# Spreading expert weights and output biases in batches of four 32-row groups, with four banks in the ring

**Profiler page.** The page is one execution under the profiler, slowest core; times in us unless marked ns, Lnnn a source line. Parts: engine busy times, 40 slices in busy tenths (PEclk is TensorE's granted clock), DMA queues, the critical chain, the costliest instruction groups (busy, mean ns, idle before and its releaser), DMA issues.

```text
span 936.2 us, 12385 instructions; the slowest of 8 cores (929.6 to 936.2 us)
## 1 busy us (share of the span) xinstructions
PE 890.8 (95%) x4212; PEld 403.9 (43%) x4297; DVE 409.5 (44%) x656; ACT 261.5 (28%) x389; POOL 230.6 (25%) x203
## 2 busy tenths in 40 slices
PE   2699998999999999999999999999999999999997
PEld 0244443444444344444444444444444444444443
DVE  1333322313322536726725653672672565353263
ACT  2567331331111531330412313133041231311200
POOL 1001000000000562425508225252540822520000
PEclk9799998999999999999999999999999999999999
DMA  9579999124624000130040022013004002001002
GB/s 171 87 127 138 168 212 170 23 46 78 103 60 165 1 1 0 46 135 1 1 180 1 1 90 90 1 46 135 1 1 181 1 1 91 1 1 55 36 1 90
DMA packets 10892, 64.08 MB, mean 68 GB/s; under 512 B 2512, under 2 KB 2896, under 8 KB 7248
## 3 DMA queue, kind: packets, MB, share of 16 engines
q0 software_dynamic: 3456, 27.99, 18.2%
q1 hardware_dynamic: 7376, 35.31, 10.1%
HBM read 74.50 MB, written 16.78 MB: 97 GB/s over the span
## 4 chain that ended last, share of the span: by engine, by line
PE 90%; DMA 5%; DVE 2%; ACT 1%; issue 1%; DVEq 0%; ACTq 0%; POOLq 0%
PE pb L426 23%; PE pb L460 23%; PE pb L340 17%; PE pb L474 12%; PE pb L294 4%; DMA WQb<-WQ 4%; PE pb L276 3%; DMA x<-xT 2%; PE pb L470 2%; PE pb L466 1%; PE pb L442 1%; PE pb L436 1%; ACT xsq L796 1%; PE pb L481 1%; DVE cumS L685 1%
## 5 line engine op out<-in xcount | busy, mean ns | idle before, releaser
L891 ACT ACTIVATE hsb<-pb,r1bS 128x512 bf16<-128x512 f32 x128 | 87.8, 687 | 228.5 <-PE pb L426 224.6
L460 PE MATMUL pb<-yn,R1Tb 128*128 128x512 bf16 x500 | 120.3, 379 | 2.4 <-DVE cumS L685 1.7
L426 PE MATMUL pb<-yn,AhF 128*128 128x512 bf16 x501 | 119.9, 379 | 2.0 <-DVE R1Tb L592 1.1
L474 PE MATMUL pb<-P,UO 128*128 128x512 bf16 x501 | 119.2, 379 | 0.4
L426 PE MATMUL pb<-yn,AhI 128*128 128x512 bf16 x502 | 114.0, 379 | 0.5
L1005 POOL TENSOR_TENSOR yn<-ybuf,accM 128x512 bf16<-128x512 f32 x56 | 69.0, 1270 | 156.3 <-ACT accM L911 156.3
L674 DVE TENSOR_TENSOR_SCAN cumS<-onesCol,carry,pb 128x512 f32<-128x512 f32 x56 | 71.6, 1279 | 79.6 <-PE pb L460 79.6
L460 PEld LDWEIGHTS pb<-yn,R1Tb 128*128 128x128 bf16 x512 | 49.8, 99 | 60.9 <-issue 3.1
L474 PEld LDWEIGHTS pb<-P,UO 128*128 128x128 bf16 x512 | 50.1, 98 | 60.2
L426 PEld LDWEIGHTS pb<-yn,AhF 128*128 128x128 bf16 x512 | 49.3, 98 | 61.3 <-issue 2.9
L426 PEld LDWEIGHTS pb<-yn,AhI 128*128 128x128 bf16 x512 | 49.4, 98 | 60.3 <-issue 2.0
(11 more groups left out here) (178 smaller groups left out, 943.5 us busy)
## 6 DMA issues: line engine op xcount, KB each, us to landing
ybuf<-xT SPq DMA_DIRECT2D x8, 2048.0 KB, 8.6
outT<-ybuf SPq DMA_DIRECT2D x32, 512.0 KB, 2.6
x<-xT POOLq DMA_DIRECT2D x8, 1024.0 KB, 12.2
Ub<-U POOLq DMA_DIRECT2D x1, 2048.0 KB, 22.4
WOTb<-WOT POOLq DMA_DIRECT2D x1, 2048.0 KB, 34.1
R1Tb<-R1T POOLq DMA_DIRECT2D x1, 2048.0 KB, 46.4
WQb<-WQ POOLq DMA_DIRECT2D x1, 2048.0 KB, 34.2
WINTb<-WINT POOLq DMA_DIRECT2D x1, 2048.0 KB, 21.9
```

The costliest lines, as they stand in the source:

```text
L426: i = e.matmul(bank[n % 2], w[:, c * D + jc * 128:c * D + (jc + 1) * 128], rch(yn[s % 2], c), start=(c == 0), stop=(c == NCH - 1))
L460: i = e.matmul(bank[k], w[:, c * KR + (kc % 4) * 128:c * KR + (kc % 4 + 1) * 128], rch(yn[s % 2], c), start=(c == 0), stop=(c == NCH - 1))
L474: i = e.matmul(bank[k], UO[:, kc * D + dc * 128:kc * D + (dc + 1) * 128], rch(P2, kc), start=False, stop=(kc == NCH - 1))
L891: e.activation(hsb[n % 6], bank[n % 2], AF.Gelu, bias=r1bS[:, k % 8:k % 8 + 1]).then_inc(S["gelu"], 1)
```

**Old kernel.**

| | before |
|---|---|
| time, median of 3 runs | 937.08 us (936.71 to 937.49) |
| time of the profiled execution | 937.98 us |
| its span, slowest core (core 6) | 936.2 us |
| the eight cores | 929.6 to 936.2 us |
| PE busy | 890.8 us, 95% |
| DVE busy | 409.5 us, 44% |
| ACT busy | 261.5 us, 28% |
| POOL busy | 230.6 us, 25% |
| chain that ended last | PE 90%, DMA 5%, DVE 2%, ACT 1%, issue 1% |

**Reference program.**

```python
# x: (8, 4096, 1024) float32; each batch element is independent
x = x + attn(layernorm(x))      # attention over channels: 8 heads of 16 channels, softmax over 16x16
x = x + ffn(layernorm(x))

def attn(x):                    # q, k l2-normalised over the tokens
    xn = x * rsqrt(mean(x*x) + 1e-6) * norm_weight
    q, k, v = split(xn @ w_qkv.T)
    return (softmax(q @ k.T * exp(temperature)) @ v).T @ w_out.T

def ffn(x):
    Q = x @ W_Q.T; K = x @ W_K.T
    invQ = Q @ W_inv.T; invK = K @ W_inv.T
    out = branch(Q, K, V_fwd, W_fwd, U_fwd, b_fwd) \
        + alpha * branch(invQ, invK, W_inv_exp, V_inv, U_inv, b_inv)
    return out @ W_O.T

def branch(Q, K, V, W, U, b):   # 8 experts of rank 64
    prod = einsum(Q, V) * cumsum(einsum(K, W), axis=tokens)       # (4096, 8, 64)
    h = gelu(Q @ router_w1.T + router_b1)
    weights = softmax(h @ router_w2.T + router_b2 + expert_bias)  # (4096, 8)
    out = einsum(prod * weights[..., None], U) + weights @ b
    return out / arange(1, 4097)[:, None]
```

**Patch.** The 16 expert weights are copied four times by a new VectorE copy (wts4), so that after the transposes each group of 32 partitions of wfm holds them. The spread of a chunk becomes a matmul of 32 rows, and four chunks go out as one batch, each on its own group of rows and into its own bank; the four bias matmuls of four output groups do the same. The ring has banks 3 to 6, and the mean of the statistics uses bank 7 after its variance is read. Spreads come as two batches behind forward router groups 0 and 3, projections behind groups 2, 4, 5, 6 and 7. The output groups of tile s-1 alternate with the inverse router groups of tile s. The bias fold is done in 64 matmuls of 128 columns, four to a batch. In the last tile the spreads follow branch pairs 5 and 7. Not shown: the layouts of the constants (bT, alpha16, Esel), the wider transposes and wfm copy, and `% 3` made `% 4` in each VectorE function that reads a ring bank.

```diff
-SPREAD_AT = [(0,), (1, 2), (3,), (4,), (5,), (6,), (7,), ()]
+
+SPREAD_AT = {0: 0, 3: 1}
+PROJ_AT = [(), (), (0, 1), (), (2,), (3, 4), (5, 6), (7,)]
...
-            if s >= 1:
-                order += [(s - 1, "wr", w) for w in SPREAD_AT[k]]
+            if s >= 1 and k in SPREAD_AT:
+                order += [(s - 1, "wr", 4 * SPREAD_AT[k] + j) for j in range(4)]
             if s + 1 < NT:
-                order.append((s + 1, "proj", k))
+                order += [(s + 1, "proj", p) for p in PROJ_AT[k]]
...
-            if s + 1 == NT and k >= 4:
-                order += [(s, "wr", 2 * (k - 4)), (s, "wr", 2 * (k - 4) + 1)]
+            if s + 1 == NT and k in (5, 7):
+                order += [(s, "wr", 2 * (k - 5) + j) for j in range(4)]
...
         for half in range(2):
             for c in range(NCH):
-                i = e.matmul(bank[4 + half][0:16, :], bTb[:, c * 16:(c + 1) * 16],
-                             WOTb[:, c * D + half * 512:c * D + (half + 1) * 512], start=(c == 0),
-                             stop=(c == NCH - 1))
-            i.then_inc(S["t_bO"], 1)
+                for j in range(4):
+                    dc = 4 * half + j
+                    i = e.matmul(bank[4][32 * j:32 * j + 32, half * 128:(half + 1) * 128],
+                                 bTb[:, c * 32:(c + 1) * 32], WOTb[:, c * D + dc * 128:c * D + (dc + 1) * 128],
+                                 start=(c == 0), stop=(c == NCH - 1), tile_position=(0, 32 * j))
+        i.then_inc(S["t_bO"], 1)
...
         def v_bank(g):
-            if g >= 3:
-                e.wait_ge(S["v_ev"], g - 2)
-            return 3 + g % 3
+            if g >= 4:
+                e.wait_ge(S["v_ev"], g - 3)
+            return 3 + g % 4
...
-        def stats(s):
+        def mean(s):
             e.wait_ge(S["splitM"], s)
-            e.wait_ge(S["cen"], NCH * s)
-            e.matmul(bank[6], negid, hiM, start=True, stop=False)
-            e.matmul(bank[6], negid, loM, start=False, stop=True).then_inc(S["negm"], 1)
+            e.wait_ge(S["var"], s)
+            e.matmul(bank[7], negid, hiM, start=True, stop=False)
+            e.matmul(bank[7], negid, loM, start=False, stop=True).then_inc(S["negm"], 1)
+
+        def squares(s):
             e.wait_ge(S["splitS"], s)
-            e.wait_ge(S["var"], s)
+            e.wait_ge(S["negm_sb"], s)
             e.matmul(bank[7], invd, hiS, start=True, stop=False)
             e.matmul(bank[7], invd, loS, start=False, stop=True).then_inc(S["msq"], 1)
...
-        def spread(s, kc):
-            k = v_bank(vslot(s, "wr", kc))
-            e.matmul(bank[k], rch(Eselb, kc, 128), wfm, start=True, stop=True).then_inc(S["v_mm"], 1)
+        def spread(s, i):
+
+            for j in range(4):
+                k = v_bank(vslot(s, "wr", 4 * i + j))
+                e.matmul(bank[k], Eselb[32 * j:32 * j + 32, i * 128:(i + 1) * 128], wfm[32 * j:32 * j + 32, :],
+                         start=True, stop=True, tile_position=(32 * j, 0)).then_inc(S["v_mm"], 1)
+
+        def out_bias(s, i):
+
+            for j in range(4):
+                k = v_bank(vslot(s, "out", 4 * i + j))
+                e.matmul(bank[k], bO[32 * j:32 * j + 32, i * 128:(i + 1) * 128], wfm[32 * j:32 * j + 32, :],
+                         start=True, stop=False, tile_position=(32 * j, 0))
 
         def out_group(s, dc):
-            k = v_bank(vslot(s, "out", dc))
-            e.matmul(bank[k], bO[:, dc * 128:(dc + 1) * 128], wfm, start=True, stop=False)
+            k = 3 + vslot(s, "out", dc) % 4
...
                 h_group(s, 0, jc)
                 if jc == 4:
                     logits(s, 0)
+                if s >= 1 and jc in SPREAD_AT:
+                    e.wait_ge(S["wfm"], s)
+                    spread(s - 1, SPREAD_AT[jc])
+                if more:
+                    for k in PROJ_AT[jc]:
+                        proj(s + 1, k)
+            for jc in range(NCH):
                 if s >= 1:
-                    if jc == 0:
-                        e.wait_ge(S["wfm"], s)
-                    for k in SPREAD_AT[jc]:
-                        spread(s - 1, k)
-                if more:
-                    proj(s + 1, jc)
-            if s >= 1:
-                for dc in range(NCH):
-                    out_group(s - 1, dc)
-            for jc in range(NCH):
+                    if jc % 4 == 0:
+                        out_bias(s - 1, jc // 4)
+                    out_group(s - 1, jc)
                 h_group(s, 1, jc)
                 if jc == 0:
                     logits(s, 1)
                 if jc == 4:
                     logits(s, 2)
-                    if more:
-                        stats(s + 1)
+                if more and jc == 3:
+                    mean(s + 1)
+                if more and jc == 5:
+                    squares(s + 1)
...
-                if last and kc >= 4:
-                    if kc == 4:
-                        e.wait_ge(S["wfm"], s + 1)
-                    spread(s, 2 * (kc - 4))
-                    spread(s, 2 * (kc - 4) + 1)
+                if last and kc in (5, 7):
+                    e.wait_ge(S["wfm"], s + 1)
+                    spread(s, (kc - 5) // 2)
         for dc in range(NCH):
+            if dc % 4 == 0:
+                out_bias(NT - 1, dc // 4)
             out_group(NT - 1, dc)
...
-            e.tensor_mul(w8, w8, smxQ.unsqueeze(2).broadcast_to([128, 8, 8])).then_inc(S["wts"], 1)
+            e.tensor_mul(w8, w8, smxQ.unsqueeze(2).broadcast_to([128, 8, 8])).then_inc(S["wprod"], 1)
+            e.wait_ge(S["wprod"], s + 1)
+            e.wait_ge(S["wt"], s)
+            e.tensor_copy(wts4.rearrange("p (k c e) -> p k c e", k=4, c=4)[:, :, :, 0:16],
+                          wts.rearrange("p (k e) -> p k e", k=4).unsqueeze(2).broadcast_to(
+                              [128, 4, 4, 16])).then_inc(S["wts"], 1)
...
-                if s >= 1:
-                    for w in SPREAD_AT[k]:
-                        weighted(s - 1, w)
+                if s >= 1 and k in SPREAD_AT:
+                    for j in range(4):
+                        weighted(s - 1, 4 * SPREAD_AT[k] + j)
                 if more:
-                    residual(s + 1, k)
-                if more and k >= 3:
-                    add_square(s + 1, k - 2)
+                    for p in PROJ_AT[k]:
+                        residual(s + 1, p)
+                        if p >= 2:
+                            add_square(s + 1, p - 1)
             if more and s == 0:
-                add_square(1, 6)
                 add_square(1, 7)
                 split_squares(1)
             if s >= 1:
                 for dc in range(NCH):
                     output(s - 1, dc)
-                    if more and dc < 2:
-                        add_square(s + 1, 6 + dc)
-                    if more and dc == 2:
+                    if more and dc == 0:
+                        add_square(s + 1, 7)
                         split_squares(s + 1)
...
                 gelu(s, jc)
                 if more and jc >= 1:
-                    square(s + 1, jc - 1)
+                    for k in PROJ_AT[jc - 1]:
+                        square(s + 1, k)
             for jc in range(NCH):
                 if more and jc == 0:
                     square(s + 1, 7)
                 gelu(s, 8 + jc)
-                if more and jc == 5:
+                if more and jc == 3:
                     mean_square(s + 1)
-                    e.activation(accM, bank[6], AF.Copy).then_inc(S["negm_sb"], 1)
+                    e.activation(accM, bank[7], AF.Copy).then_inc(S["negm_sb"], 1)
```

More of the change, by code:

```diff
@@ L52, in _host_prep @@
     w["U"] = _pack_cm(u)
-    w["bT"] = _pack_cm(np.concatenate([g["L0_ffn_b_fwd"].T, g["L0_ffn_b_inv"].T], axis=1))
+    bt = np.zeros((D, 32), dtype=np.float32)
+    bt[:, 0:16] = np.concatenate([g["L0_ffn_b_fwd"].T, g["L0_ffn_b_inv"].T], axis=1)
+    w["bT"] = _pack_cm(bt)
     r2t = _pack_cm(np.ascontiguousarray(g["L0_ffn_router_w2"].T)).reshape(128, NCH, KEXP)
@@ L71, in _host_prep @@
     w["alpha"] = np.ascontiguousarray(np.repeat(alpha, 128).reshape(128, 1))
-    w["alpha16"] = np.concatenate([np.ones(8, np.float32), np.repeat(alpha, 8)]).reshape(16, 1)
+    al = np.zeros((4, 32, 1), dtype=np.float32)
+    al[:, 0:8] = 1.0
+    al[:, 8:16] = alpha
+    w["alpha16"] = al.reshape(128, 1)
     w["ident"] = np.eye(128, dtype=np.float32)
@@ L81, in _host_prep @@
     w["nvinv"] = nv.reshape(128, -1)
-    esel = np.zeros((128, NCH, 128), dtype=np.float32)
+    esel = np.zeros((4, 32, 2, 128), dtype=np.float32)
     for kc in range(NCH):
         for p in range(128):
-            esel[2 * kc + p // 64, kc, p] = 1.0
-    w["Esel"] = esel.reshape(128, -1)
+            esel[kc % 4, 2 * kc + p // 64, kc // 4, p] = 1.0
+    w["Esel"] = esel.reshape(128, 256)
     return xs, w
@@ L137, in build_program @@
         ("WINT", [128, NCH * D]), ("R1T", [128, NCH * D]), ("WOT", [128, NCH * D]),
```

(47 more changed lines are left out.)

**Predicted.** The prediction took TensorE, busy 95% of the span, to bound the kernel in the eight token tiles. Its sum was 937 - 14 + 21 + 2.4 + 1 = 947 us; it predicted 946 us, range 936 to 952.

**Outcome.** The edit cost 3.0% of the run time.

| | before | after |
|---|---|---|
| time, median | 936.74 us | 965.48 us |
| ratio to before | | 1.030 (95% interval 1.028 to 1.031) |
| time of the profiled execution | 937.98 us | 964.25 us |
| its span, slowest core | 936.2 us | 962.7 us (core 7) |
| the eight cores | 929.6 to 936.2 us | 957.3 to 962.7 us |

The change makes the kernel 3.0% slower. All eight cores are longer, by 23 to 29 us, and the mean clock of all eight is lower.

A forecast was written before the change was run, and what follows sets the result against it.

The forecast's parts named there:

- The direction: Whole kernel: slower by over 0.2%, chance 0.79; within 0.2% had 0.08, faster by over 0.2% had 0.13.
- The main cause of the slowdown: First bias batch of a tile, right behind the last projection: its last matmul waits for that projection's bank, 21 us.
- The step that failed: TensorE at the first bias batch: 3.5 us of wait in each of six tiles, entered in the sum as 21 us.
- The wait: First bias batch in six tiles with both a projection and an output: 3.5 us each, 21 us.
- its path: Behind the router group: gelu 0.69, square 0.62, addition 0.81, residual 0.68 us, with the matmul's end some 3.0 us.
- something more for VectorE's queue: VectorE since the second spread: four weighted products, six residuals, five additions, 11 us against about 9 of TensorE, lengthen the wait.
- The saving: 128 spreading and bias matmuls become 32 batches on TensorE: 0.44 us saved per batch, together 14 us, at best 21.
- 2.4 us more of waits: Last tile: batches wait for a product, then four weighted products before the output biases, about 2.4 us more than before.
- the bias fold: The bias fold in narrow pieces was to cost about 1 us.

**Why the prediction was wrong.**

The forecast was 946 us, slower, in a range of 936 to 952; the kernel took 965.5. The direction and the place were right, and the size was not.

**The main cause of the slowdown, as forecast: a batch of four bias matmuls needs four banks at once.** It stands right behind the last projection of the next tile, so its last matmul waits until VectorE has read that projection's bank (the residual). VectorE has additions of squares between the residuals. In the trace the four matmuls of the batch start over 4.0 us, in six tiles: 24 us. With only VectorE's order changed, the residuals ahead of the additions, the batch spread over 1.9 us and the kernel took 942.6 us, 22.9 less. With the batch one router group later as well, the waits were gone and the kernel took 931.9 us. With the bias matmuls out of their batch, one ahead of each output group, they were gone too, at 944.9 us.

**The step that failed: a wait was counted at its own length only.** The sum had no term for TensorE's clock. Behind each wait of 4 us the granted clock stood at half (1.2 of 2.4 GHz) for 3.4 us, and eight matmuls took 2.7 us instead of 1.73. That costs 1.7 us each time, and with the last tile it came seven times: 12 us of the 19.5 that the forecast fell short. It was tested: with 18 matmuls whose result is not used in the place of each wait of the six tiles, and nothing else changed, the clock stayed up in those tiles and the kernel took 954.8 us, 10.7 less. The Trainium skill, "TensorE: Matmul & The Clock Gate", section "HAM oscillation — how this bites in real kernels", describes such a return to the half clock at recurring waits and counts the throttled time at one half; the trace agrees, with 3.41 us at half clock for 1.7 us.

**The wait was undersized, 3.5 for 4.0 us, and its path was not quite the one named.** The forecast built it from a gelu, a square, its addition and the last residual (3.0 us), and something more for VectorE's queue. In the trace the queue alone gives it. From the second batch of spreads (542.07 us) to the bias batch (551.14) TensorE took 9.1 us, forecast 9. VectorE began with the spreads' products at 542.99 and was done with the last residual at 555.00: 12.0 us, forecast 11. It worked without a gap from 548.21 on; the addition of chunk 5 began at 553.26, though its square was ready at 552.45. The five additions of that queue took 5.2 us, where 0.81 each, their mean before, had made it 4.0. That is 3 us more in the six tiles.

The additions are longer because of GpSimd, as far as the traces show it. An addition that began with GpSimd idle took 0.68 to 0.69 us. One that began while GpSimd added to its own sum, which the same residuals release, ended 0.55 us after GpSimd did, in all 192 cases on the eight cores, whether it took 1.15 or 1.55 us: GpSimd's 547.94 + 1.26 = 549.20 us and VectorE's 548.21 + 1.54 = 549.75 us are one such pair. On average an addition took 1.10 us, 0.81 before. No run took GpSimd's work away.

**The saving was right.** I put a batch of four at 0.42 us, where four full matmuls take 0.86, because the router's batch of four column groups takes 0.42: 14 us in all. The tile with outputs and no projection, where nothing waits, fell from 61.74 to 60.03 us with four batches: 0.43 us each, 13.7 us for 32. The Trainium skill, the same page, section "Measured speedup vs the span model", gives 3.07 times for four 32-row matmuls of 512 columns; here the gain between full-height groups is 0.86 / 0.42, 2.1 times, and the measurement decides.

**The ends.** For the last tile I had 2.4 us more of waits. From its transposes to the end it came out 1.7 us longer in all, made of 1.7 saved, 1.7 for one half clock stretch and so some 1.7 of waits. The part up to the transposes of the first tile was 2.4 us longer, where 1 was forecast for the bias fold. On every core 1.6 us of that lie in the first tile itself (61.0 us before, 62.6 after), where TensorE waits 1.4 us for a gelu: ScalarE takes it up behind the square of the last projection, whose residual comes late from the same queue on VectorE. With the residuals ahead of the additions the tile still took 62.4 us, with 1.2 us of waiting for GpSimd's sums instead. What the fold costs is not resolved: before the first tile the cores of one kernel differ by 5 to 6 us.

The sum as measured on the slowest cores: -13.7 (batches) + 24.1 (waits in six tiles) + 11.9 (clock) + 1.7 (waits at the end) + 2.4 (start) = 26.4 us, against 26.5 between the spans. The forecast had -14 + 21 + 2.4 + 1 = 10.4 us, which makes 947.4, and was put at 946. The waits, which the forecast saw, cost more than the batches save; the clock made a loss of 15 us into one of 27. Between the medians the loss is 28.7 us; the last 2 us are not traced.

**What to carry to other kernels.**

A batch that fills several banks at once takes away the slack that a ring gives: list the last reader of each bank and what stands ahead of it in its engine's queue, and put the batch a group of full matmuls away from it. When a wait on the bounding TensorE comes to several microseconds, look for the granted clock behind it and add what it costs; 4.0 us of waits cost 5.7 here. Price a small matmul by its passage into and out of the 32-row form, not by its columns.

**What the runs showed that I had not expected.**

- The granted clock fell behind every wait of 4.0 us, six on each of eight cores, although three bias matmuls ran inside it, and never behind those of 1.86 us. In the last tile eight 32-row matmuls start over 3.5 us, with the same spacing in four of the kernels. There the clock fell on all eight cores of the changed kernel, on six of the kernel with the unused matmuls, on two with the residuals first, and with the batch later as well on five in one execution and on three in another; why not on all is open.
- 3.9 us of matmuls with unused results in the place of each wait made the kernel 10.7 us faster.
- One 32-row matmul between full-height groups cost 0.41 us, and four in different row groups 0.42 us.
- VectorE's addition of float32 and bf16 tiles took 0.69 us alone; beside GpSimd's additions it ended 0.55 us after GpSimd's, and took 1.15 to 1.55 us.
